# Layer 2 of a four-layer graph network: the biases written into the accumulation bank by VectorE instead of by a product of flags and stacked biases

## What was changed

VectorE writes, for each tile, `bias_sum * ownerc[:, T] + bias_own` into the bank of psum_o, with one operation over 128 x 512. `bias_own` is b_self and `bias_sum` is b_neigh, each loaded into all 128 partitions; `ownerc` is a column per tile, in SBUF, made earlier by the kernel. TensorE waits for that (`s_preset`) and adds its 24 products onto what is in the bank. The product with the flags, the flags' transfer for each tile, the stacked bias and its making (ScalarE and VectorE at the start of the layer) are gone. The two weight loads for layer 3, which the same queue issued between groups, are issued after the first sum of the layer.

```diff
--- before.py
+++ after.py
@@ -1700,9 +1700,7 @@
         gamma, beta = e.sb("gamma", [P, D], F32), e.sb("beta", [P, D], F32)
         neg_half = e.sb("neghalf", [P, 2], F32)
 
-        bf, br, bias = e.sb("bf", [4, D], F32), e.sb("br", [4, D], F32R), e.sb("bias", [P, D], F32R)
-        has = e.ring("has", 2, [P, P], F32R)
-        ones_f = e.sb("onesf", [4, P], F32)
+        bias_own, bias_sum = e.sb("biasown", [P, D], F32), e.sb("biassum", [P, D], F32)
         G, X = e.ring("G", R, [P, EXT], F32), e.ring("X", U, [P, EXT], F32)
         H = e.ring("H", U, [P, D], F32)
         sel = e.ring("sel", 2, [P, P], F32)
@@ -1716,8 +1714,7 @@
         psum_h = [e.ps(f"ph{i}", [P, C, P]) for i in range(2)]
         psum_o = [e.ps(f"po{i}", [P, D]) for i in range(4)]
 
-        s_load, s_const, s_hi, s_prep, s_zero = (e.sem(n) for n in ("s_load", "s_const", "s_hi", "s_prep", "s_zero"))
-        s_ones, s_has = e.sem("s_ones"), e.sems("s_has", 2)
+        s_load, s_const, s_preset = (e.sem(n) for n in ("s_load", "s_const", "s_preset"))
         s_G, s_X, s_put = e.sems("s_G", R), e.sems("s_X", U), e.sems("s_put", R)
         s_Gn, s_H, s_XB = (e.sem(n) for n in ("s_Gn", "s_H", "s_XB"))
         s_sel = e.sem("s_sel")
@@ -1732,22 +1729,11 @@
         def _(sp):
             sp.dma_start(gamma[:, :], io.L2_gamma.partition_broadcast(P)).then_inc(s_load, 16)
             sp.dma_start(beta[:, :], io.L2_beta.partition_broadcast(P)).then_inc(s_load, 16)
-            sp.dma_start(bf[0:2, :], io.L2_bs.partition_broadcast(2)).then_inc(s_load, 16)
-            sp.dma_start(bf[2:4, :], io.L2_bn.partition_broadcast(2)).then_inc(s_load, 16)
+            sp.dma_start(bias_own[:, :], io.L2_bs.partition_broadcast(P)).then_inc(s_load, 16)
+            sp.dma_start(bias_sum[:, :], io.L2_bn.partition_broadcast(P)).then_inc(s_load, 16)
             sp.wait_ge(s_load, 64)
-            sp.wait_ge(s_ones, 1)
-
-            def load_has(T):
-                s = T.slot(2)
-                wait(sp, s_prod, T.t - 1)
-                sp.sem_inc(tick, 1)
-                sp.dma_start(has[s][2:4, :].bitcast(F32), g.ownerdram[:, bass.ds(T.t, 1), :]).then_inc(s_has[s], 16)
-
-            def body(i):
-                for u in range(U):
-                    at(i, u, 1, U, NT, load_has)
-
-            pipeline(sp, GR, 1, 0, body, between=lambda n: W.load_one(sp, n))
+            sp.wait_ge(s_summed, 1)
+            W.load(sp)
 
         @block.gpsimd
         def _(pool):
@@ -1772,7 +1758,7 @@
             def lengths_y(T):
                 s = T.slot(R)
                 if T.t == 0:
-                    pool.wait_ge(s_const, 2 + 2 * R)
+                    pool.wait_ge(s_const, 1 + 2 * R)
                 wait(pool, s_rows, T.t - 2)
                 ln_y.make_scales(pool, T, neg_half, ylen[:, s:s + 2])
 
@@ -1831,12 +1817,6 @@
                     at(i, u, 1, U, NT, high_sum)
                     at(i, u, 3, U, NT, norm_in)
 
-            act.wait_ge(s_load, 64)
-            nc.scalar.copy(br[:, :], bf[:, :]).then_inc(s_hi, 1)
-            act.wait_ge(s_const, 1)
-            act.wait_ge(s_zero, 3)
-            nc.scalar.copy(has[0][0:4, :], ones_f[:, :])
-            nc.scalar.copy(has[1][0:4, :], ones_f[:, :]).then_inc(s_ones, 1)
             pipeline(act, GR, 1, 0, body, between=lambda n: W.split_high(act, n))
 
         @block.vector
@@ -1862,6 +1842,13 @@
                 wait(dve, s_summed, T.t - 1)
                 dve.tensor_scalar(sel[s][:, :], g.selrows["S"][:, one, 0:P], g.keycol["S"][:, one], g.rdeg[:, one],
                                   ALU.is_equal, ALU.mult).then_inc(s_sel, 1)
+
+            def preset(T):
+
+                s = T.slot(R)
+                wait(dve, s_rows, T.t - 3)
+                dve.scalar_tensor_tensor(psum_o[s][:, :], bias_sum[:, :], g.ownerc[:, bass.ds(T.t, 1)], bias_own[:, :],
+                                         ALU.mult, ALU.add).then_inc(s_preset, 1)
 
             def add_own(T):
 
@@ -1902,6 +1889,7 @@
                 for u in range(U):
                     at(i, u, -1, U, NT, add_own)
                     at(i, u, -1, U, NT, finish_y)
+                    at(i, u, 1, U, NT, preset)
                     at(i, u, 1, U, NT, carried)
                     at(i, u, 1, U, NT, low_own)
                     at(i, u, 1, U, NT, low_sum)
@@ -1918,18 +1906,12 @@
                             at(i, u, n, U, NT, finish_rows)
                         at(i, u, 3, U, NT, select)
 
-            for t in (*has, bias):
-                dve.memset(t[:, :].bitcast(F32), 0.0).then_inc(s_zero, 1)
-            dve.memset(ones_f[:, :], 1.0).then_inc(s_const, 1)
             dve.memset(neg_half[:, :], -0.5).then_inc(s_const, 1)
             for s in range(R):
                 dve.memset(carry[s][:, :], 0.0).then_inc(s_const, 1)
                 dve.memset(rows[:, s, BIAS + 1:EXT], 0.0).then_inc(s_const, 1)
             dve.wait_ge(s_load, 64)
-            dve.wait_ge(s_const, 2 + 2 * R)
-            dve.wait_ge(s_hi, 1)
-            dve.wait_ge(s_zero, 3)
-            stack_bias(dve, g, bf, br[:, :].bitcast(F32), bias, s_prep, 0)
+            dve.wait_ge(s_const, 1 + 2 * R)
             pipeline(dve, GR, 1, 1, body)
 
         @block.tensor
@@ -1951,15 +1933,11 @@
 
             def multiply(T):
                 s, o = T.slot(2), psum_o[T.slot(R)][:, :]
-                if isinstance(T.t, int) and T.t == 0:
-                    pe.wait_ge(s_prep, 3)
-                pe.wait_ge(s_has[s], 16 * (T.use(2) + 1))
-                wait(pe, s_rows, T.t - 3)
-                pe.matmul(o, has[s][:, :], bias[:, :], start=True, stop=False)
+                pe.wait_ge(s_preset, T.t + 1)
                 pe.wait_ge(s_Hlo, T.t + 1)
-                product(pe, o, Hhi[s], Hlo[s], g.Whi[1], g.Wlo[1], False, False)
+                product(pe, o, Hhi[s], Hlo[s], g.Whi[1], g.Wlo[1], False, False, True)
                 pe.wait_ge(s_Tlo, T.t + 1)
-                product(pe, o, Thi[s], Tlo[s], g.Whi[0], g.Wlo[0], False, True).then_inc(s_prod, 1)
+                product(pe, o, Thi[s], Tlo[s], g.Whi[0], g.Wlo[0], False, True, True).then_inc(s_prod, 1)
 
             def body(i):
                 for u in range(U):
```

## The program it belongs to

```python
def _L2_gnn_ref(h, edge_index, W_self, b_self, W_neigh, b_neigh, ln_gamma, ln_beta):
    src, dst = edge_index[0], edge_index[1]
    msg = h[dst] @ W_neigh.T + b_neigh
    neigh = jax.ops.segment_sum(msg, src, num_segments=n)
    deg = jax.ops.segment_sum(jnp.ones(src.shape, h.dtype), src, num_segments=n)
    neigh = neigh / jnp.maximum(deg, 1.0)[:, None]
    out = jax.nn.relu(h @ W_self.T + b_self + neigh)
    x = h + out
    ...                      # layer norm of x with ln_gamma, ln_beta

h = jnp.maximum(_layernorm(x), 0.0)
x = x + _L2_gnn_ref(h, edge_index, ...)
```

## The kernel as it stood

| what | value |
|---|---|
| median of 3 runs | 2760.44 us (2759.67 to 2761.7) |
| the profiled execution, its own time | 2758.56 us |
| span of its profile | 2756.8 us |
| granted clock of TensorE, mean | 0.982 |
| busy over the span | PE 2502.5 us (91%), DVE 2011.3 (73%), POOL 1728.9 (63%), ACT 1396.0 (51%) |
| layer 2, stretch 2000 to 2050 us: busy of 50 us | PE 50.00, DVE 41.62, POOL 35.96, ACT 18.39; clock 1.00 |

### Its profile

The page is one execution under the profiler, slowest core; times in us unless marked ns, Lnnn a source line. Parts: engine busy times, 40 slices in busy tenths (PEclk is TensorE's granted clock), DMA queues, the critical chain, the costliest instruction groups (busy, mean ns, idle before and its releaser), DMA issues. The chain is left out here.

```text
span 2756.8 us, 47795 instructions
## 1 busy us (share of the span) xinstructions
PE 2502.5 (91%) x13886; PEld 2133.7 (77%) x13886; DVE 2011.3 (73%) x5263; ACT 1396.0 (51%) x2911; POOL 1728.9 (63%) x1851
## 2 busy tenths in 40 slices
PE   3666399998999959999999889999999699999998
PEld 3444288887888859999999778888888588888886
DVE  7888666664666638888777768888888566666666
ACT  0766155555888845556555334333333255555554
POOL 0777255554777766777777468777777455555553
PEclk9999999999999979999999989999999899999999
DMA  8889533533455543343333144333333255555553
GB/s 252 242 247 240 178 91 113 151 123 114 140 161 165 179 143 109 116 131 110 114 116 113 65 134 131 121 112 114 110 116 109 93 148 154 153 151 151 153 152 115
DMA packets 146050, 388.14 MB, mean 141 GB/s; under 512 B 34371, under 2 KB 34691, under 8 KB 145314
## 3 DMA queue, kind: packets, MB, share of 16 engines
q0 software_dynamic: 101408, 304.38, 37.0%
q1 hardware_dynamic: 44498, 82.14, 10.1%
HBM read 261.83 MB, written 149.12 MB: 149 GB/s over the span
## 5 line engine op out<-in xcount | busy, mean ns | idle before, releaser
L1662 PE MATMUL c_pu<-c_Zhi,parts 128*128 128x256 f32 x640 | 182.1, 284 | 5.3 <-DVE c_Zlo L1580 5.3
L805 POOL DMA_INDIRECT f_Gsrc<-rows,indexS x80 | 76.9, 962 | 172.2 <-PE f_phsrc L2163 163.3
L2079 ACT ACTIVATE f_Mhi<-f_pm 128x512 fp32r<-128x512 f32 x80 | 47.8, 598 | 265.6 <-DVE f_pm L2112 258.9
L1664 PE MATMUL c_pu<-c_Zhi,parts 128*128 128x256 f32 x640 | 181.7, 284 | 0.0
L1663 PE MATMUL c_pu<-c_Zlo,parts 128*128 128x256 f32 x640 | 180.5, 282 | 0.0
L2103 DVE TENSOR_TENSOR f_Hlosrc<-f_phsrc,f_Hhisrc 128x512 fp32r<-128x512 f32 x80 | 55.3, 691 | 158.7 <-ACT f_Hhisrc L2073 158.7
L1821 ACT CAST d_Hhi<-d_ph 128x512 fp32r<-128x512 f32 x80 | 46.8, 584 | 230.1 <-PE d_ph L1942 230.0
L809 POOL DMA_INDIRECT h<-a_rows,indexD x80 | 80.4, 1005 | 120.1 <-ACT a_rows L1158 113.6
L1549 ACT ACTIVATE c_pu<-c_pu,c_b1col 128x256 f32<-128x256 f32 x160 | 61.6, 448 | 164.2 <-PE c_pu L1664 164.2
L784 PE MATMUL b_po<-parts,b_Thi 128*128 128x512 f32 x320 | 133.1, 416 | 2.3 <-ACT b_po L1150 2.1
L784 PE MATMUL a_po<-parts,a_Thi 128*128 128x512 f32 x320 | 132.7, 415 | 0.2
(11 more groups left out here) (461 smaller groups left out, 9611.2 us busy)
## 6 DMA issues: line engine op xcount, KB each, us to landing
rows<-r_xt SPq DMA_DIRECT2D x40, 520.0 KB
h<-q_zerorow SPq DMA_DIRECT2D x80, 256.0 KB
r_xt<-in_x SPq DMA_DIRECT2D x80, 256.0 KB, 4.9
a_wstage<-in_L_W SPq DMA_DIRECT2D x3, 1024.0 KB, 5.6
selrowsD<-selD SPq DMA_DIRECT2D x1, 2640.0 KB, 8.7
selrowsS<-selS SPq DMA_DIRECT2D x1, 2640.0 KB, 9.1
q_keyrowD<-in_dst POOLq DMA_DIRECT2D x1, 2560.0 KB, 17.1
q_keyrowS<-in_src POOLq DMA_DIRECT2D x1, 2560.0 KB, 30.9
```

The source lines that it names most:

```text
L805: return pool.indirect_dma_start(out, None, table, bass.IndirectOffsetOnAxis(ap=rows, axis=0))
L1662: pe.matmul(psum_u[:, o, :], g.Whi[2][:, c, cols], Zhi[:, c, :], start=c == 0, stop=False)
L1664: ins = pe.matmul(psum_u[:, o, :], g.Wlo[2][:, c, cols], Zhi[:, c, :], start=False, stop=c == C - 1)
L2079: nc.scalar.activation(Mhi[s][:, :], psum_m[s][:, :], ACT.Relu).then_inc(s_Mhi, 1)
```

## Expected

The prediction took VectorE to become the bound, at 6.975 us per tile against TensorE's 7.05 before: 0.075 us less over 80 tiles is 6 us, so 2760.4 - 6 = 2754 us, range 2738 to 2769 us.

## Measured

Run time stayed within half a per cent, down by 0.38%.

| what | before | after |
|---|---|---|
| median | 2760.18 us (6 runs, 2758.31 to 2761.7) | 2750.07 us (6 runs, 2748.38 to 2750.43) |
| ratio | | 0.9962, 95% interval 0.9949 to 0.9975 |
| span of the profile | 2756.8 us | 2748.0 us |
| layer 2: issue of its first load to layer 3's first matmul | 1590.59 to 2183.26: 592.67 us | 1592.89 to 2174.12: 581.23 us |

The change makes the kernel 10.1 us faster. In the two profiles layer 2 is 11.4 us shorter. The layers around it have the same code, and layer 2's first load was issued between 1588.42 and 1592.89 us in the seven profiles of this study, so the single spans carry that scatter and layer 2 is best read by itself.

The account below looks back on a forecast made before the run.

Parts of the forecast that it names:

- TensorE bounds the layer, and nobody waits for the transfer of flags: Layer 2 before the change: TensorE sets the pace at 7.05 us per tile; the per-tile flag transfer counts as zero.
- The product is worth 0.31 us per tile: TensorE's row in layer 2: removing the product of flags frees its own place, 0.31 us (1905.13 to 1905.44).
- the sum for TensorE: Layer 2: TensorE would need 6.74 us per tile without the product, 25 us less over 80 tiles if nothing else bound.
- VectorE needs 6.975 us per tile with the write and becomes the bound: Layer 2: VectorE's own 6.32 us plus the new operation gives 6.975 us per tile, more than TensorE's 6.74.
- The write itself: VectorE in layer 2: one more operation over 128x512 costs about 0.655 us per tile, read from two like operations.
- The forecast's 6.32 us for VectorE without the write: VectorE's own need per tile in layer 2: 7.05 less 0.63 us waiting for products and 0.10 us overlap.
- A gain of 6 us: Layer 2 with VectorE as bound: 0.075 us less per tile, 6 us over 80 tiles.
- The start of the layer would get up to 1 us shorter: Start of layer 2: making the stacked bias goes, estimated at 1 us or less.
- The way to the other side, that VectorE's operations are held up: Layer 2: without slack, 0.15 us more holding per tile gives 7.125 us per tile, 2766 us; slower by over 0.2%: chance 0.24.
- the chance of a slower kernel: Whole kernel: slower by over 0.2% was given a chance of 0.24.

## Afterwards

### Why the time fell as forecast, and which steps of the forecast missed

The main cause of the measured outcome: TensorE set the pace of layer 2 before the change and still sets it after, and the product of flags and biases that was taken out was worth 0.226 us in each of 80 tiles. TensorE's step, the time from one tile to the next, fell from 7.05 to 6.83 us, which is 17.4 us over the 77 steps from tile 2 on. Layer 2 as a whole became 11.4 us shorter in the two profiles. With neither the product nor VectorE's write the step was the same 6.83 us, layer 2 was 17.6 us shorter than before, and the kernel took 2742.3 us. VectorE's write of the biases gives 6.2 us of layer 2 back. With the write the whole kernel took 2750.1 us, against 2760.2 before.

**TensorE bounds the layer, and nobody waits for the transfer of flags: right.** From 2000 to 2050 us TensorE was busy in 50.00 of 50 us, before and after, at a granted clock of 1.00, and 7.05 us per tile became 6.83. No wait of TensorE for the flags stands in the waits from 1700 to 2100 us.

**The product is worth 0.31 us per tile: wrong, it is worth 0.226.** This is the term that was mis-sized in the sum for TensorE (6.74 us expected, 6.83 measured). 0.31 us was the distance between the start of the product of flags and the next one. But that distance belongs to the first product of 512 columns behind the twelve small ones, whichever it is: in the kernel after, the first of the 24 products has it, from 1907.54 to 1907.85. Taking one out of the row shifts the long place on and removes an ordinary one.

**VectorE needs 6.975 us per tile with the write and becomes the bound: wrong.** Measured where it doesn't wait, it needs 6.63 us in the tiles ahead of the loop and 6.82 us in the loop (eight tiles in 54.56 us in the kernel after; 54.45 us in a kernel with both the write and the product), so TensorE with 6.83 is still the slower of the two, by a hundredth. The write itself was sized right: 0.655 us was expected, 0.67 us until the next operation starts was measured. The forecast's 6.32 us for VectorE without the write fitted the kernel it was read from: with neither the product nor the write, VectorE made two tiles in 12.74 us where it was catching up, 6.37 each. The step that failed is the sum of the two: one of VectorE's operations was being drawn out in that state, and no longer is once the write stands ahead of it. It is the one that makes the variance of the new rows (number of them | busy us, mean ns of one | us idle before them; 1700 to 2100 us, first before and then after):

```profile
L862 DVE TENSOR_SCALAR d_lnxvar<-d_lnxmv 128x2 f32<-128x2 f32 x28 | 12.7, 454 | 1.0
L862 DVE TENSOR_SCALAR d_lnxvar<-d_lnxmv 128x2 f32<-128x2 f32 x30 | 5.1, 171 | 1.0
```

It stands in every second tile, so this is 0.14 us per tile, most of the 0.155 us missed. Before, it ended together with GpSimd's additions of beta; after, VectorE runs later against GpSimd and it starts behind them:

```profile
1907.89 2.55 POOL L1770 TENSOR_TENSOR d_X<-d_X,d_beta 128x512 f32<-128x512 f32 x2
1910.05 0.42 DVE L862 TENSOR_SCALAR d_lnxvar<-d_lnxmv 128x2 f32<-128x2 f32 x1
```

```profile
1906.66 2.53 POOL L1756 TENSOR_TENSOR d_X<-d_X,d_beta 128x512 f32<-128x512 f32 x2
1909.90 0.17 DVE L862 TENSOR_SCALAR d_lnxvar<-d_lnxmv 128x2 f32<-128x2 f32 x1
```

In the kernel without the write, where VectorE runs early again, it took 483 ns. That the additions are what drew it out is read from these places; no run took them away and left VectorE early.

**A gain of 6 us: the right way, but 10.1 us were measured, and that it came so near is partly luck, since two misses partly cancel.** By the forecast TensorE could have given 25 us, and VectorE would have kept 19 of them back in all tiles. In fact TensorE gave 17.4 us, and VectorE took its part in two places only. First, GpSimd makes the low parts of layer 3's weights in two operations of 4.63 us, and each holds VectorE's choice matrix for about 3 us. Before, VectorE had 0.63 us of slack per tile and made that up within five tiles; afterwards it gains 0.2 us per tile between the first and the second and almost nothing in the loop behind them, and after the second one TensorE waited 2.6 us at tiles 20 and 21. With these two operations cut to one column the wait was gone and the kernel took 2746.2 us. Second, VectorE ends the layer later behind TensorE: from the start of TensorE's last tile to the first matmul of layer 3 it is 35.7 us, against 32.5 before and 32.4 without the write. In the last tiles before that one write lasted 2.46 us instead of 0.76, beside GpSimd's additions of beta (2120.34 to 2122.88, the write 2120.99 to 2123.45).

**The start of the layer would get up to 1 us shorter: about that was gained, and lost again on a term that was left out.** Stacking the biases is gone, and from TensorE's first matmul of the layer to tile 2 it is 10.11 us instead of 11.09. But the first matmul comes 7.17 us after the layer's first load instead of 5.97: both biases now go to 128 partitions, and VectorE waits for the second of them before its first choice matrix. At tile 2 the kernel after is 0.2 us later. The forecast had no cost for these larger loads; that they make the 1.2 us is argued from the waits, and it fits a kernel that loads the biases in both ways, with six loads instead of four, where the first matmul comes 9.23 us after the first load.

**The way to the other side, that VectorE's operations are held up: real, but hardly met in this kernel.** With the write made twice the kernel took 2897.7 us, since in the loop one write of every second tile lasted 3.6 us instead of 0.76, over GpSimd's additions of beta to the own rows. With the additions cut to one column as well it took 2797.7 us. In the kernel after, only two of the 80 writes were held (they lasted 3.77 and 2.46 us), because the write ends about 0.9 us before the additions begin (1905.80 and 1906.66). The forecast put this risk at 0.15 us per tile; had the two met in every second tile, it would have been over nine times as much, 2.8 us in every two tiles. So the outcome hangs on when two engines meet, and no wait in the code sets the write against the additions, and the chance of a slower kernel was not idle.

The Trainium skill, in "SBUF — State Buffer", section "Who interferes with whom", says that a VectorE instruction with two SBUF inputs contends with a GpSimd instruction that reads SBUF. The traces agree: both biases lie in SBUF, and the write took its usual time once the additions were cut. Its section "Summary: rules for kernel authors" says that the second of the two to issue is fully blocked until the first finishes. That the write waits to the end agrees: it ended 0.56 us after GpSimd's two additions, which took 2.49 us together. On the order the records differ from what that would give: with the write made twice, the held write's record begins 0.55 us before GpSimd's additions, and it is the write that waited. Whether a record's start is the moment that decides is open.

### What to carry to other kernels

To price one matmul in a dense row, take the distance between ordinary neighbours, not the distance of the one that stands first behind matmuls of another kind: here that place went to its successor. When work moves to an engine, its need read before the move plus the new operation isn't the need after it, since the shift can end or begin a hold-up. When work moves to an engine with slack, the mean slack is not the whole answer: look for the rare long hold-ups that the slack used to absorb, and for whether the engine falls behind for good after them. An operation with both inputs in SBUF, moved to VectorE, has to be set against GpSimd's operations in time, since one meeting cost here 2.84 us, nearly four times the operation itself.

### What the runs showed of the hardware that was not expected

- With the write made twice, a VectorE operation of 0.76 us that was still running by its record when GpSimd's additions began was drawn out to 0.56 us after their end: 3.60 us, in every second tile. GpSimd's additions cost that kernel 100 us in all.
- The first 512-column product behind twelve matmuls of 128 columns takes 0.31 us to the next start, the others 0.23 us, in the kernel before (the product of flags) and in the kernel after (a product of the layer).
- Drawing out can go away when an engine runs later: the same tiny operation of VectorE over 128x2 took 454 ns on average before and 171 ns after, with nothing changed in it.
